# Projection weights of a gated-attention and feed-forward layer: cast by the transfers that load them, queued by POOL

**Trace summary.** The page is one execution under the profiler, slowest core; times in us unless marked ns, Lnnn a source line. Parts: engine busy times, 40 slices in busy tenths (PEclk is TensorE's granted clock), DMA queues, the critical chain, the costliest instruction groups (busy, mean ns, idle before and its releaser), DMA issues.

```text
span 1751.0 us, 40808 instructions; the slowest of 8 cores (1740.7 to 1751.0 us)
## 1 busy us (share of the span) xinstructions
PE 1651.5 (94%) x13108; PEld 951.1 (54%) x13108; DVE 1310.2 (75%) x2234; ACT 1113.0 (64%) x1589; POOL 589.1 (34%) x316
## 2 busy tenths in 40 slices
PE   2699999999999999679999999999999999999998
PEld 2477777777777767334444444444444444444443
DVE  5476679997677898667778677786777867778674
ACT  2456666666666666576667666676666766667663
POOL 4255555555555555232121221212212122121220
PEclk9899999999999999889999999999999999999999
DMA  9687666666676666454334243443434433333322
GB/s 297 212 245 212 176 166 180 166 162 176 169 187 163 170 167 167 143 153 126 103 106 127 94 121 103 116 120 92 119 103 118 118 95 117 103 118 118 103 85 66
DMA packets 176066, 248.68 MB, mean 142 GB/s; under 512 B 65904, under 2 KB 119056, under 8 KB 175728
## 3 DMA queue, kind: packets, MB, share of 16 engines
q1 hardware_dynamic: 175344, 245.73, 49.5%
q0 software_dynamic: 512, 0.35, 0.2%
HBM read 172.61 MB, written 64.88 MB: 136 GB/s over the span
## 4 chain that ended last, share of the span: by engine, by line
PE 81%; DMA 6%; DVE 4%; issue 3%; ACT 3%; SPq 2%; DVEq 0%; ACTq 0%; POOL 0%; POOLq 0%
PE PY L799 24%; PE PH L634 23%; PE PYW L828 6%; PE PC L580 5%; PE PA L590 5%; PE PB L590 5%; PE PA L580 5%; SPq L336 1%; DMA W2Q<-Wq 1%; DVE PX L1084 1%; DMA scr_att<-GO 1%; DMA W2Q<-Wg 1%; DMA WST<-w2t 1%; PE PB L667 1%; PE PB L670 1%
## 5 line engine op out<-in xcount | busy, mean ns | idle before, releaser
L634 PE MATMUL PH<-W1Q,XNT 128*128 128x512 fp8e4 x2048 | 449.9, 380 | 14.3 <-DVE HG L1112 13.6
L799 PE MATMUL PY<-W2Q,HQF 128*128 128x512 fp8e4 x2032 | 451.7, 381 | 3.8 <-DVE HQF L1136 3.8
L634 PEld LDWEIGHTS PH<-W1Q,XNT 128*128 128x128 bf16 x2048 | 200.7, 98 | 258.0 <-issue 18.7
L799 PEld LDWEIGHTS PY<-W2Q,HQF 128*128 128x128 bf16 x2032 | 199.4, 98 | 245.9 <-issue 8.1
L561 POOL TENSOR_TENSOR ATN<-ATBB,RR 128x1024 bf16<-128x1024 bf16 x32 | 60.8, 1900 | 545.8 <-DVE RR L1198 545.8
L1112 DVE SCALAR_TENSOR_TENSOR HG<-PH,A1ALL,B1BC 128x1024 f32<-128x1024 f32 x128 | 163.6, 1278 | 8.8 <-PE PH L634 7.3
L1467 ACT ACTIVATE HQI<-HG,QS 128x1024 int8<-128x1024 f32 x128 | 136.5, 1137 | 45.5 <-DVE QS L1207 45.5
L1119 DVE TENSOR_REDUCE HMX<-HG 128x1 f32<-128x1024 f32 x128 | 155.1, 1212 | 0.0
L1458 ACT ACTIVATE DUMPB<-HG 128x1024 bf16<-128x1024 f32 x128 | 135.3, 1057 | 25.9 <-ACT HG L1452 24.8
L573 POOL TENSOR_TENSOR XB<-X,B2BC 128x1024 f32<-128x1024 f32 x32 | 75.4, 2356 | 214.6 <-DVE YOUT L1226 214.6
L1452 ACT ACTIVATE HG<-HG 128x1024 f32<-128x1024 f32 x128 | 134.8, 1053 | 20.0 <-DVE HG L1112 19.5
(11 more groups left out here) (189 smaller groups left out, 2703.2 us busy)
## 6 DMA issues: line engine op xcount, KB each, us to landing
X<-x SPq DMA_DIRECT2D x64, 512.0 KB, 5.6
WST<-w1t SPq DMA_DIRECT2D x64, 512.0 KB, 4.0
WST<-w2t SPq DMA_DIRECT2D x64, 512.0 KB, 4.3
scr_hq<-HQI SPq DMA_DIRECT2D x128, 128.0 KB, 1.9
HQS<-scr_hq SPq DMA_DIRECT2D x128, 128.0 KB, 3.2
y<-YOUT SPq DMA_DIRECT2D x31, 512.0 KB, 2.7
scr_g<-GO SPq DMA_DIRECT2D x32, 256.0 KB, 4.0
QZ<-QT SPq DMA_DIRECT2D x64, 128.0 KB, 6.2
```

Source lines behind the costliest of these rows:

```text
L634: m = e.matmul(PH[pr % 2][:, ns * 512:(ns + 1) * 512], XNT[c % 2][:, kt, :], W1Q[:, lo:lo + 512], start=(kt == 0), stop=(kt == 7))
L799: m = e.matmul(PY[:, ns * 512:(ns + 1) * 512], HQF[:, kt, :], W2Q[:, kt * E + ns * 512: kt * E + (ns + 1) * 512], start=(kt == 0), stop=(k ...
```

**Timings so far.**

- time, median of 3 runs: 1754.46 us
- profiled execution: 1752.6 us, span 1751.0 us on the slowest core
- TensorE busy: 1651.5 us, 94% of the span
- VectorE, ScalarE, POOL busy: 75%, 64%, 34%
- start of chunk 1 on TensorE (Wk): 73.73 us
- product with Wg, 32 chunks: 118.5 us, 3.7 us a chunk
- POOL's second memset of EX and its select: 1.80 and 2.21 us
- the chain that ended last: TensorE 81%, DMA 6%, VectorE 4%, ScalarE 3%

**Task.**

```python
xn = layernorm(x)                              # 4096 x 1024 per core
q = l2norm(xn @ Wq); k = l2norm(xn @ Wk); v = xn @ Wv     # 16 heads of 64
dt = softplus(xn @ Wa + dt_bias)
cum = cumsum(log(exp(-exp(A_log) * dt) + 1e-8))
out = ((q @ k.T) * tril(exp(cum_i - cum_j))) @ v
attn = (rmsnorm(out) * silu(xn @ Wg)) @ Wo
h = gelu(bitlinear(xn, w1) + b1)               # ternary weights, int8 activations
y = x + attn + (bitlinear(h, w2) + b2)
```

**Modification.** POOL issues four transfers of 1 MB for each projection. They read fp32 from HBM and write bf16 into WK, WQ, WV and WG. Wk comes ahead of Wa and the constants, the other three behind the constants and ahead of POOL's masks. All casts of projections and their waits are gone. Wo still arrives in fp32, in half of the old memory, at chunks 1 and 2. Wa is laid out on the host as 128x128. The product of chunk 0 with Wg and its copy out are done in chunk 1, before the turn of XN. Some memsets of VectorE come later. In the loop the fourth weight piece of each chunk (on VectorE the third as well near the end) is placed behind Q2E on VectorE and behind the copy to GO on ScalarE.

```diff
 def pool(e):
-        e.dma_start(out=WST[0][:, 0:128].rearrange("p (k h) -> p k h", h=H),
-                    in_=dWa.rearrange("(k p) h -> p k h", p=128)).then_inc(d_wa, 16)
+        def project(k):
+            dw, W = W4[k]
+            for j in range(4):
+                e.dma_start(out=W[:, 2 * j * E:2 * (j + 1) * E].rearrange("p (k n) -> p k n", k=2),
+                            in_=dw[j * 256:(j + 1) * 256, :].rearrange(
+                                "(k p) n -> p k n", p=128)).then_inc(d_w4[k], 16)
+
+        project(0)
+        e.dma_start(out=WST[0][:, 0:128], in_=dWa).then_inc(d_wa, 16)
         e.wait_ge(s_init, 2)
         for dst, src in consts:
             e.dma_start(out=dst, in_=src).then_inc(d_const, 16)
-        e.wait_ge(s_init, 16)
+        for k in (1, 2, 3):
+            project(k)
+        e.wait_ge(s_init, 12)
 def pe(e):
                 if c == 0:
-                    for p in range(2):
-                        e.wait_ge(s_cast[p], 4)
+                    e.wait_ge(d_w4[0], 64)
                 e.wait_ge(s_xnt, c + 1)
-                if c:
+                if c >= 2:
                     e.wait_ge(s_gb, c)
                 turned(PA, WK, c, s_k)
...
+            if c == 1:
+                e.wait_ge(d_w4[3], 64)
+                e.wait_ge(s_e, 1)
+                plain(PA, WG, 0, s_g)
             if c + 1 < NCH:
                 e.wait_ge(s_xn, c + 2)
-                if a >= 0:
+                if c == 1:
+                    e.wait_ge(s_gb, 1)
+                elif a >= 0:
                     e.wait_ge(s_e, 2 * a + 1)
...
 def dve(e):
-            else:
+            elif c < NCH - 1:
                 weights(c, 2)
-                weights(c, 3)
...
                 e.tensor_scalar(out=Q2E[:, c * 16:(c + 1) * 16], in0=PT[:, 64:80], scalar1=1e-24,
                                 scalar2=1e-6, op0=OP.max, op1=OP.mult).then_inc(s_qn, 1)
+            if c >= NCH - 1:
+                weights(c, 2)
+            weights(c, 3)
 def act(e):
+            if 1 <= c < NCH:
+                e.wait_ge(s_g, c + 1)
+                if o >= 0:
+                    e.wait_ge(d_satt, 16 * (o + 1))
+                else:
+                    e.wait_ge(d_sg, 16 * c)
+                e.copy(out=GO[:], in_=PA[:]).then_inc(s_gb, 1)
             weights(c, 3)
...
-            if c == 0:
-                project(3)
-            if c < NCH:
-                e.wait_ge(s_g, c + 1)
-                if o >= 0:
-                    e.wait_ge(d_satt, 16 * (o + 1))
-                elif c:
-                    e.wait_ge(d_sg, 16 * c)
-                e.copy(out=GO[:], in_=PA[:]).then_inc(s_gb, 1)
```

More of the change, by code:

```diff
@@ L46, in build_program @@
     dWo = nc.dram_tensor("Wo", [E, E], F32, kind="ExternalInput").ap()
-    dWa = nc.dram_tensor("Wa", [E, H], F32, kind="ExternalInput").ap()
+    dWa = nc.dram_tensor("Wa", [128, 128], F32, kind="ExternalInput").ap()
     dAlog = nc.dram_tensor("A_log", [1, H], F32, kind="ExternalInput").ap()
@@ L201, in build_program @@
     d_const, d_bias = sem("d_const"), sem("d_bias")
-    d_stg = [sem("d_stg%d" % i) for i in range(16)]
+    d_stg = [sem("d_stg%d" % i) for i in range(8)]
     d_wa, d_swo, d_wo = sem("d_wa"), sem("d_swo"), sem("d_wo")
@@ L209, in build_program @@
     s_tk, s_kz, s_tl, s_lt = sem("s_tk"), sem("s_kz"), sem("s_tl"), sem("s_lt")
-    s_cast = sem2("s_cast")
+    d_w4 = [sem("d_w4%d" % i) for i in range(4)]
     s_wab, s_rmsh, s_wob = sem("s_wab"), sem("s_rmsh"), sem("s_wob")
@@ L274, in build_program @@
     W4 = [(dWk, WK), (dWq, WQ), (dWv, WV), (dWg, WG)]
[L277 to L281, removed]
+    SLOTA = W1Q[:].bitcast(F32)
     WOB = W2Q[:].bitcast(BF16)
@@ L329, in load_w, with load_o @@
             e.dma_start(out=WST[n % 2][:], in_=piece(n)[0]).then_inc(d_wst[n % 2], 16)
[L331 to L336, removed]
+        def load_o(i):
+            e.dma_start(out=SLOTA[:, i * E:(i + 1) * E],
+                        in_=dWo[i * 128:(i + 1) * 128, :]).then_inc(d_stg[i], 16)
         def blocks(scratch, r, w, j):
@@ L353, in load_xq, with store_g @@
                             in_=blocks(sXQ, c, 256, q)).then_inc(d_xr, 16)
+        def store_g(c):
+            e.wait_ge(s_gb, c + 1)
+            e.dma_start(out=sG[c * C:(c + 1) * C, :], in_=GO[:]).then_inc(d_sg, 16)
         load_x(0)
         e.dma_start(out=IDB[:], in_=dIdb).then_inc(d_idb, 16)
[L357 to L360, removed]
         load_x(1)
-        for n in range(16, 32):
-            load_p(n)
         for i in range(NCH + 2):
@@ L385, in sp @@
                 load_w(4 * c - 1)
+            if c == 1:
+                store_g(0)
             if 0 <= o < NCH:
@@ L394, in sp @@
                 load_w(4 * c + 1)
-                e.wait_ge(s_gb, c + 1)
-                e.dma_start(out=sG[c * C:(c + 1) * C, :], in_=GO[:]).then_inc(d_sg, 16)
+                if c:
+                    store_g(c)
             if c in (1, 2):
-                for n in range(28 + 4 * c, 32 + 4 * c):
-                    load_p(n)
+                for n in range(4 * c - 4, 4 * c):
+                    load_o(n)
             if c in (3, 4):
@@ L684, in pe @@
                 if c == 0:
-                    for p in range(2):
-                        e.wait_ge(s_cast[p], 8)
+                    e.wait_ge(d_w4[1], 64)
                 elif o < 0:
@@ L721, in pe @@
                 if c == 0:
-                    for p in range(2):
-                        e.wait_ge(s_cast[p], 12)
+                    e.wait_ge(d_w4[2], 64)
                 if o >= 0:
@@ L749, in pe @@
             if c < NCH:
-                if c == 0:
-                    for p in range(2):
-                        e.wait_ge(s_cast[p], 16)
-                    e.wait_ge(s_kt, 1)
-                else:
+                if c:
                     e.wait_ge(s_e, 2 * a + 1)
-                plain(PA, WG, c, s_g, (s_xnt, c + 2) if c + 1 < NCH else None)
+                    plain(PA, WG, c, s_g, (s_xnt, c + 2) if c + 1 < NCH else None)
                 e.wait_ge(s_qsq, c + 1)
@@ L867, in rows @@
             e.tensor_copy(out=XNT[j % 2][:].rearrange("p k t -> p (k t)"), in_=PAT).then_inc(s_xnt, 1)
-        for t, v in ((BLKF, 0.0), (SELB, 0.0), (KZ, 0.0), (QZ, 0.0), (RD, 0.0), (M, 0.0), (MSB, 0.0), (STG, 0.0),
-                     (ONES, 1.0), (C1E5, 1e-5), (C1E6, 1e-6), (C1E8, 1e-8), (CL10, LN2_10)):
+        for t, v in ((BLKF, 0.0), (SELB, 0.0), (STG, 0.0), (ONES, 1.0), (C1E5, 1e-5), (C1E6, 1e-6),
+                     (C1E8, 1e-8), (CL10, LN2_10)):
             e.memset(t[:], v).then_inc(s_init, 1)
-        e.wait_ge(s_init, 13)
+        e.wait_ge(s_init, 8)
         e.memset(STG[:, 48:64], 1.0).then_inc(s_init, 1)
@@ L877, in dve @@
         front2(0)
+        e.memset(RD[:], 0.0).then_inc(s_init, 1)
         rows(0)
[L880 to L884, removed]
+        for t in (KZ, QZ, M, MSB):
+            e.memset(t[:], 0.0).then_inc(s_init, 1)
         def scaled(i):
-            n = 32 + i
-            e.wait_ge(d_stg[n % 16], 16 * (n // 16 + 1))
+            e.wait_ge(d_stg[i], 16)
             if i == 0:
                 e.wait_ge(s_rmsh, 1)
-                e.wait_ge(s_cast[0], 16)
-                e.wait_ge(s_cast[1], 16)
-            e.tensor_scalar(out=WOB[:, i * E:(i + 1) * E], in0=slot(n),
+            e.tensor_scalar(out=WOB[:, i * E:(i + 1) * E], in0=SLOTA[:, i * E:(i + 1) * E],
                             scalar1=RMSH[:, i % 2:i % 2 + 1], scalar2=None, op0=OP.mult).then_inc(s_wob, 1)
-        project(0)
         e.wait_ge(d_const, NCONST)
+        e.wait_ge(s_init, 16)
         e.tensor_copy(out=RD[0:48, :, :],
@@ L908, in dve @@
         e.wait_ge(s_init, NINIT)
-        project(1)
         bch = Chain(s_bch)
@@ L1057, in dve @@
             if c == 0:
-                project(2)
-                project(3)
                 rows(1)
@@ L1085, in dve @@
                                  EX[:, hf * 1024:(hf + 1) * 1024]).then_inc(s_p, 1)
-            if c == NCH:
-                weights(c, 2)
-                weights(c, 3)
             if c < NCH:
@@ L1280, in act @@
         z = {k: v[:] for k, v in SZ.items()}
-        e.wait_ge(s_init, 16)
+        e.wait_ge(s_init, 11)
         def front_a(c):
@@ L1410, in act @@
                 e.activation(out=EGB[p][64:128, :], in_=CC[64:128, 17:32:2], func=AF.Exp).then_inc(s_eg, 1)
-            if c == 0:
-                project(2)
-            weights(c, 2)
+            if c != NCH:
+                weights(c, 2)
             if c < NCH:
@@ L1419, in act @@
                 e.copy(out=VB[p][:], in_=PB[:]).then_inc(s_vb, 1)
+            if c == 1:
+                e.wait_ge(s_g, 1)
+                e.copy(out=GO[:], in_=PA[:]).then_inc(s_gb, 1)
             if 0 <= a < NCH:
@@ L1429, in act @@
                 e.activation(out=EW[p][:], in_=z["wcc"], func=AF.Exp, bias=CL10[:]).then_inc(s_ew, 1)
+            if c == NCH:
+                weights(c, 2)
+            if 1 <= c < NCH:
```

(4 more changed lines are left out.)

**Predicted.** HBM bytes bound the start, TensorE the rest. Chunk 1's earlier start (4.7 us) cancels Wg's moved product (4.7 us); the loop order gives 3 us back, hence 1751 us, range 1736 to 1768.

**Outcome.** New time over old: 1.0125, so slower.

The changed kernel takes 1.0125 of the time of before, 95% interval 1.0095 to 1.0154. The others took 1752.87 to 1754.46 us before and 1774.51 and 1776.84 us with the change. So it is about 22 us slower (0.0125 of 1754), outside the range of 1736 to 1768 us.

What follows compares the result with a forecast made beforehand.

Steps and rivals of the forecast that it cites:

- The mechanism of the queue: Start: POOL's first copy of EX into RD waits in the same in-order queue behind twelve megabytes; about 6 us from issue before.
- the end of POOL's two rounds near 67 us: Before chunk 1: after the first copy, second memset, select and second copy take some 7 us, so s_rdz comes near 67 us.
- chunk 1 near 69: Start of chunk 1: after s_rdz and POOL's square of QT (1.9 us), near 69 us instead of 73.7.
- The seven microseconds between the rounds: POOL before chunk 1: second memset, select and second copy of EX into RD, some 7 us.
- Wg should land near 60 us: Start: fp32 read at the same rate, POOL filling the queue from the first microsecond; gains 4 to 5 us.
- the term for the loop order: Every chunk: copy of GO and Q2E ahead of the fourth weight piece; 3 us back of TensorE's 5.2 and 4.2 us waits.
- The square of QT: POOL before chunk 1: the square, 1.9 us, can't start before s_rdz near 67 us.
- Wg's product for chunk 0, 4.7 us: Moved into chunk 1: costs 3.7 us plus about 1 us for the copy out of PA; cancels chunk 1's earlier start.
- The side named for a slower outcome: Start: casting transfers at half rate, Wg near 105 us, chunk 1 waiting until about 112, about 1790 us; chance 0.04 for over 2% slower.

**Why the prediction was wrong.**

**The main cause of the measured outcome.** The change is about 22 us slower chiefly because two small copies, which POOL needs before it may go on to chunk 0, were left in the queue that the change had filled with the projections. The first of these copies of EX into RD landed 43.9 us after its issue; POOL's square of QT came at 77.7 us instead of 46.7, and TensorE stood still 17.1 us for it. With only these two copies queued by SyncE the ratio fell from 1.0125 to 1.0020, 18 us less, and chunk 1 then started at 66.1 us, against 80.3 in the changed kernel and 73.7 in the one before. So the casting loads by themselves did not make chunk 1 late. The second cost is the new order of the weight pieces in the loop: with that order alone put back the ratio was 1.0057, 12 us less. With both undone it was 0.9964, 28 us less and faster than before the change; the two costs come to more than 22 us because the rest of the change gains some 6.

**The mechanism of the queue was right, its times were not.** The prediction saw that the copy would stand behind twelve megabytes and put Wg's landing near 60 us, the end of POOL's two rounds near 67 us and chunk 1 near 69. The trace has the copy behind Wg at 70.1, the second one at 76.9 and chunk 1 at 80.3. The seven microseconds between the rounds were sized right (70.1 to 76.9). In the sum two terms failed. One is "Wg should land near 60 us", ten too early, which is nearly all of the 11 us by which chunk 1 came later than forecast. The other is the term for the loop order, 15 us off and treated below. Together they account for the 25 us between 1751 and 1776; the rest of the sum was off by about 2 us, since chunk 1 grew by 6.7 us instead of 4.7.

Wg was to gain 5 us because the casting loads would fill the first ten microseconds. They did not: the DMA share there fell from 0.79 to 0.72, and with the bytes of the casts doubled the window read about 2.0 MB instead of 1.85, where the windows from 20 to 40 us before read 3.4. After that the cast hardly slowed the reading: from 50 to 60 us POOL's queue wrote 1.66 MB, so it read 3.3 MB, and by 60 us both kernels had read about 18 MB. What the prediction did not count is the other queue. Before, one queue carried everything in order and held the later pieces of x and w1 behind Wg; in the changed kernel they travelled beside it in SyncE's queue, 3.25 MB by 60 us instead of 1.05 ahead of Wg. An estimate from these numbers: 2.2 MB more at 340 GB/s are 6 us. No run held x and w1 back to show it. So in place of a gain of 5 us there was a loss: with Wg's product alone put back into chunk 0, TensorE began it at 70.5 us on the slowest core, against 66.8 before, and between 66.8 and 72.2 over all cores. The page "DMA: Bandwidth & Descriptors" of the Trainium skill, section "SWDGE vs HWDGE vs iDMA", says that a cast during a transfer is tied to GpSimd's queue, and that the two kinds of queue are separate inside each DMA engine, which serves them in turn. The trace agrees on the second: with the same copy in SyncE's queue POOL waited 6.5 us for it, and not 43.5, while the projections were still loading.

**The square of QT behind it.** That POOL's program order would hold it back was foreseen. What was not followed further: TensorE idles 17.1 us at this point, the granted clock is 0.50 from 70 to 80 us (the level of 1.2 GHz), and chunk 1's first product takes 5.63 us. With the copies moved TensorE idled 13.6 us ahead of Wv's product instead. That product took 6.29 us at a granted clock of 0.50, but the clock was back at 1.00 from 64 us on, and chunk 1's first product took 3.73 us. Chunk 1 as a whole then took 23.7 us instead of 25.0, so the late start cost 1.3 us more than its own length.

**Wg's product for chunk 0, 4.7 us, was undersized and judged in the wrong place.** Moving this product and its copy into chunk 1 was to cost 4.7 us. Chunk 1 grew from 18.3 to 25.0 us. With the product put back into chunk 0 the kernel won 9 us and chunk 1 took 19.9 us. 5.4 us of the growth are the product, its copy and the waits (23.7 minus 18.3, read where the clock was full), and the other 1.3 us went with the slower clock. More important, the prediction set it against an earlier start of chunk 1 as if moving it were needed. It was not: Wg landed while TensorE was waiting for POOL anyway, so in its old place the product cost nothing. Whether that holds once the copies are moved, and chunk 1 could start before Wg has landed, no run shows.

**The loop order: 3 us back expected, 12 us lost.** This step failed in its sign, and it is the larger of the two misses. Placing the fourth weight piece behind Q2E and behind the copy to GO was to give back 3 of the 9.4 us that TensorE waited for these two. They did nearly go, but the prediction did not ask what the moved work would now stand in front of. From 300 to 400 us, where weight pieces are made ternary, VectorE is busy 93% in both kernels. A chunk of the kernel before in that stretch (timeline; the ternary work on the piece stands ahead of these rows):

```profile
315.83 3.73 PE L580 MATMUL PA<-XNT,WK 128*128 128x128 bf16 x64 [0.73 <-ACT GO L1441]
...
318.98 0.16 DVE L1091 TENSOR_SCALAR Q2E<-PT 128x16 f32<-128x16 f32 x1
...
320.60 0.17 DVE L975 TENSOR_TENSOR s_z<-PT,DTBB 128x16 f32<-128x16 f32 x1
...
322.91 0.99 ACT L1377 CAST GO<-PB 128x1024 bf16<-128x1024 f32 x1
...
324.59 0.61 PE L597 MATMUL PB<-IDB,KT 128*128 128x128 bf16 x8
```

And of the changed kernel:

```profile
405.04 3.74 PE L581 MATMUL PA<-XNT,WK 128*128 128x128 bf16 x64
...
408.49 0.16 DVE L1077 TENSOR_SCALAR Q2E<-PT 128x16 f32<-128x16 f32 x1
408.57 1.55 DVE L939 TENSOR_SCALAR W1Q<-WI 128x1024 fp8e4<-128x1024 int8 x1
...
411.59 0.18 DVE L967 TENSOR_TENSOR s_z<-PT,DTBB 128x16 f32<-128x16 f32 x1
...
413.89 0.99 ACT L1358 CAST GO<-PB 128x1024 bf16<-128x1024 f32 x1
...
415.03 0.61 PE L598 MATMUL PB<-IDB,KT 128*128 128x128 bf16 x8 [0.77 <-ACT GO L1358]
```

The ternary piece (1.55 us) slipped between Q2E and z, so z comes 3.1 us after Q2E instead of 1.6. The chain from z over ScalarE's exponentials to the copy of PB into GO is late, and TensorE reaches the turn of KT 10.0 us after it began the product with Wk, not 8.8. That is 1.2 us between these two chunks, of which 0.7 us, the wait ahead of the product with Wk, is won back. Over the ten chunks with w1 the changed kernel takes 5.6 us more than the one before, and over the six with w2 2.1 more; beside the run with only the order put back it is 5.8 and 5.4 us, 11.2 of the 12. Two runs showed that the cost is one of the pair: with VectorE's order alone restored the ratio was 1.0149 and with ScalarE's alone 1.0117, since the piece passes from one engine to the other. Where one engine handles it early and the other late, the early one waits (14.9 us and 11.6 us between 265 and 455 us).

**The side named for a slower outcome** was transfers at half rate and 1790 us. The outcome was slower, but not through that: Wg had landed by 70.1 us, not 105, and no stretch of pure casting ran at half the rate.

**What to carry to other kernels.**

Before a queue is filled with megabytes, list every small transfer that the same queue carries afterwards, and what waits for each: those go ahead of the bulk or into another queue. List as well what the bulk itself used to hold back: in a queue of its own it shares the DMA engines with transfers that stood behind it before. Work that stands in somebody's idle time is free where it is; moving it out to let a chunk start sooner pays only if that start is not held by something else. Where a piece of work passes from one engine to another, both places move together, and the question is which short chain each new place now stands in front of.

**What the runs showed of the hardware that was not expected.**

A queue of POOL that was filled 16 transfers deep delayed a 64 KB copy to 43.9 us; with the two copies in SyncE's queue, while the casting loads were running, the median from issue to landing was 6.8 us. Casting transfers of 1 MB read each were issued in under 3.1 us for four, and in a window with hardly any other traffic they read 3.3 MB in 10 us, against 3.4 MB of plain loads: a cast from fp32 to bf16 cost almost no reading rate. Bytes of a casting transfer in the profile are those written: 8.39 MB less over the run, with the same 172.61 MB read from HBM, so its GB/s must be doubled before it is compared.
